# A new order of feed-forward pieces, transposes and one copy in the merged batches of a two-layer transformer kernel

## What was changed

Gate/up pieces 2, 3, 6 and 7 and the first half of the down projection go from behind a step's value product to between its two score products. Two calls of `turn_enc` go from between the score products to behind the value product. On VectorE the third copy of a gate/up piece goes ahead of the last rounding of hidden values. Nothing is added or removed.

```diff
@@ dve_batch0
                 round_gate_up(f, 1)
                 normalise_enc(u)
+                round_gate_up(f, 2)
                 if f:
                     round_hid(f - 1, 3)
-                round_gate_up(f, 2)
                 take_enc(u + 1)
@@ TensorE, units; between the first score product and the second
                     if b and (k, sc) == (1, 2):
                         up0(b - 1, 1)
-                    if (k, sc) == (2, 1):
-                        turn_enc(u - 1)
-                    if b >= 2 and (k, sc) == (2, 2):
-                        down0(b - 2, 1)
-                    if b and (k, sc) == (2, 3):
-                        up0(b - 1, 4)
-                    if b and (k, sc) == (3, 0):
-                        up0(b - 1, 5)
-                    if (k, sc) == (3, 2):
-                        turn_enc(u - 1)
-
-                    if sc < NCH - 1:
-                        scores(u, 2 * sc + 3)
-                    elif u < UNITS - 1:
-                        scores(u + 1, 1)
-                    encoded(u, sc)
-
-                    if b and (k, sc) == (0, 3):
-                        turn_x_b16(b - 1)
-                    if (k, sc) == (1, 2):
-                        turn_enc(u - 1)
                     if b and (k, sc) == (1, 3):
                         up0(b - 1, 2)
                     if b and (k, sc) == (2, 0):
                         up0(b - 1, 3)
                     if b >= 2 and (k, sc) == (2, 1):
                         pe.wait_ge(hid_r_ready, (b - 1) * (FT // 2))
                         pe.wait_ge(gate_up_rounded, (b - 1) * FT + FT // 2)
                         down0(b - 2, 0)
+                    if b >= 2 and (k, sc) == (2, 2):
+                        down0(b - 2, 1)
+                    if b and (k, sc) == (2, 3):
+                        up0(b - 1, 4)
+                    if b and (k, sc) == (3, 0):
+                        up0(b - 1, 5)
                     if b and (k, sc) == (3, 1):
                         up0(b - 1, 6)
                     if b and (k, sc) == (3, 2):
                         up0(b - 1, 7)
+
+                    if sc < NCH - 1:
+                        scores(u, 2 * sc + 3)
+                    elif u < UNITS - 1:
+                        scores(u + 1, 1)
+                    encoded(u, sc)
+
+                    if b and (k, sc) == (0, 3):
+                        turn_x_b16(b - 1)
+                    if (k, sc) == (1, 2):
+                        turn_enc(u - 1)
+                    if (k, sc) in ((2, 1), (3, 2)):
+                        turn_enc(u - 1)
```

More of the change, by code:

```diff
@@ L1426, in _ @@
                         up0(b - 1, 1)
-                    if (k, sc) == (2, 1):
-                        turn_enc(u - 1)
+                    if b and (k, sc) == (1, 3):
+                        up0(b - 1, 2)
+                    if b and (k, sc) == (2, 0):
+                        up0(b - 1, 3)
+                    if b >= 2 and (k, sc) == (2, 1):
+                        pe.wait_ge(hid_r_ready, (b - 1) * (FT // 2))
+                        pe.wait_ge(gate_up_rounded, (b - 1) * FT + FT // 2)
+                        down0(b - 2, 0)
                     if b >= 2 and (k, sc) == (2, 2):
@@ L1434, in _ @@
                         up0(b - 1, 5)
-                    if (k, sc) == (3, 2):
-                        turn_enc(u - 1)
+                    if b and (k, sc) == (3, 1):
+                        up0(b - 1, 6)
+                    if b and (k, sc) == (3, 2):
+                        up0(b - 1, 7)
                     if sc < NCH - 1:
```

## The computation

```python
def _L0_attn_ref(x, ...):          # B, T = 4, 512; 16 heads of 16; 4 key/value heads
    ...
    logits = jnp.einsum('btkgh,bskh->bkgts', q * scale, k)
    probs = jax.nn.softmax(logits.astype(jnp.float32), axis=-1).astype(logits.dtype)
    encoded = jnp.einsum('bkgts,bskh->btkgh', probs, v)
    return jnp.dot(encoded.reshape(B, T, N * H), out_kernel)

def _L0_ffn_ref(x, w_gating, w_linear):   # _qdot: operands rounded to 8 bits, result in bf16
    gate_value = jax.nn.gelu(_qdot(x, w_gating[0]))
    activations = gate_value * _qdot(x, w_gating[1])
    return _qdot(activations, w_linear)

x = _layernorm(x + _L0_attn_ref(x, ...))
x = _layernorm(x + _L0_ffn_ref(x, ...))
x = _layernorm(x + _L1_attn_ref(x, ...))   # a linear attention of 16 heads
x = _layernorm(x + _L1_ffn_ref(x, ...))
```

## The kernel as it stood

| | before |
|---|---|
| median of 3 runs | 1183.59 us |
| the profiled execution | 1182.74 us, span 1180.9 us |
| TensorE busy (span) | 1094.2 us, 93% |
| VectorE busy | 862.5 us, 73% |
| ScalarE busy | 618.6 us, 52% |
| chain that ended last, by engine | PE 59%, DVE 19%, issue 11%, ACT 9% |
| granted TensorE clock, mean | 0.975 |
| first and last exponential of the units | 76.3 us, 264.0 us |

### Its profile

One profiled execution on the slowest core, in us unless ns is written; L12 is line 12 of the kernel. 1 busy time (PEld: TensorE's weight loads), 2 busy tenths in 40 slices (PEclk: granted clock), 3 DMA queues, 4 the chain that ended last, 5 costly groups with the idle time before them and its releaser, 6 DMA issues.

```text
span 1180.9 us, 23793 instructions
## 1 busy us (share of the span) xinstructions
PE 1094.2 (93%) x8763; PEld 694.7 (59%) x8776; DVE 862.5 (73%) x1712; ACT 618.6 (52%) x1860; POOL 89.4 (8%) x64
## 2 busy tenths in 40 slices
PE   5757989897889999999999999999999999999998
PEld 3422333334556676867666866666866767666665
DVE  3767457788788888678888568888568888576446
ACT  3767787875465555145555245555245555333332
POOL 1100000000130000100101000101000100100001
PEclk8879999998999999999999999999999999999999
DMA  2511000201200000000000000000002001000000
GB/s 66 207 36 68 1 32 1 81 32 32 90 1 1 0 0 1 19 2 2 0 0 19 1 1 1 0 0 18 1 1 77 0 0 36 1 19 1 36 36 36
DMA packets 7839, 28.21 MB, mean 24 GB/s; under 512 B 1632, under 2 KB 2656, under 8 KB 6880
## 3 DMA queue, kind: packets, MB, share of 16 engines
q1 hardware_dynamic: 7776, 27.35, 6.4%
HBM read 21.05 MB, written 2.10 MB: 20 GB/s over the span
## 4 chain that ended last, share of the span: by engine, by line
PE 59%; DVE 19%; issue 11%; ACT 9%; DMA 1%; POOL 1%; ACTq 0%; POOLq 0%; DVEq 0%
PE ps L1508 10%; PE ps L1686 7%; PE ps L1822 6%; ACT region_b_sb L568 5%; PE ps L1637 5%; PE ps L1523 5%; DVE region_a_sb L1005 4%; PE ps L1833 3%; PE ps L1620 3%; PE ps L1548 2%; PE ps L1349 2%; DVE region_b_sb L1035 2%; PE ps L1631 2%; ACT region_b_sb L459 2%; DVE region_b_sb L1073 2%
## 5 line engine op out<-in xcount | busy, mean ns | idle before, releaser
L1523 PE MATMUL ps<-region_a_sb 128*128 (+1 forms) x768 | 187.1, 381 | 3.2 <-DVE region_b_sb L969 2.5
L1508 PE MATMUL ps<-region_a_sb 128*128 128x512 f16 x576 | 132.4, 382 | 8.2 <-issue 7.0
L459 ACT ACTIVATE region_b_sb<-ps 128x1024 f32<-128x1024 f32 x128 | 123.1, 1027 | 28.3 <-PE ps L1339 28.2
L532 ACT ACTIVATE region_b_sb<-ps 128x256 f32<-128x256 f32 x128 | 52.0, 406 | 132.3 <-PE ps L1523 132.3
L1523 PEld LDWEIGHTS ps<-region_a_sb 128*128 128x128 f16 x768 | 72.6, 99 | 73.5 <-issue 5.9
L991 DVE RECIPROCAL region_b_sb<-region_b_sb 128x512 f32<-128x512 f32 x32 | 107.3, 3353 | 1.1
L1508 PEld LDWEIGHTS ps<-region_a_sb 128*128 (+1 forms) x576 | 56.2, 99 | 70.5 <-issue 10.6
L386 POOL TENSOR_TENSOR region_b_sb<-region_b_sb,half_sb 128x8 f32<-128x8 f32 x32 | 52.4, 1638 | 575.4 <-DVE region_b_sb L996 575.4
L557 ACT ACTIVATE region_a_sb<-ps 128x128 f32<-128x128 f32 x256 | 67.1, 284 | 43.0 <-PE ps L1637 43.0
L568 ACT ACTIVATE region_b_sb<-ps,region_b_sb 128x64 f32<-128x64 f32 x256 | 78.0, 335 | 15.9 <-DVE region_b_sb L1073 14.7
L1686 PE MATMUL ps<-w_out_sb,region_b_sb 128*128 128x256 f16 x768 | 85.8, 273 | 0.0
(11 more groups left out here) (184 smaller groups left out, 2038.9 us busy)
## 6 DMA issues: line engine op xcount, KB each, us to landing
w_out_sb<-in_w_all SPq DMA_DIRECT2D x16, 448.0 KB, 4.1
xs_sb<-x_sb SPq DMA_DIRECT2D x8, 512.0 KB, 3.4
region_b_sb<-in_w_ff SPq DMA_DIRECT2D x3, 1024.0 KB, 4.8
region_b_sb<-in_x_t SPq DMA_DIRECT2D x4, 512.0 KB, 3.4
x_sb<-in_x SPq DMA_DIRECT2D x1, 2048.0 KB, 7.8
region_b_sb<-in_w_out SPq DMA_DIRECT2D x1, 2048.0 KB, 8.8
region_a_sb<-in_w_ug SPq DMA_DIRECT2D x1, 2048.0 KB, 8.2
out_x<-x_sb SPq DMA_DIRECT2D x3, 512.0 KB, 2.6
```

Source lines behind the costliest of these rows:

```text
L459: nc.scalar.activation(probs[:, s % 4], ps[:, 2 * (s % 2):2 * (s % 2) + 2, :], ACT.Exp).then_inc(exp_done, 1)
L1508: last = nc.tensor.matmul(ps[:, bank, :], columns_of(w, k, p, n * 128, 128), xp[:, k, :], start=(i == 0), stop=(i == len(products) - 1))
L1523: last = nc.tensor.matmul(ps[:, c % 2, :], xp[:, k, c * TOK:(c + 1) * TOK], columns_of(w, k, p, QKS, VG), start=(i == 0), stop=(i == len(p ...
```

## On the chip

The kernel now needs 1.1% more time.

| | before | after |
|---|---|---|
| median | 1183.57 us (4 runs, 1182.83 to 1185.04) | 1196.11 us (4 runs, 1195.23 to 1200.70) |
| the profiled execution | 1182.74 us, span 1180.9 us | 1196.23 us, span 1194.4 us |
| TensorE busy | 1094.2 us | 1096.7 us |
| VectorE busy | 862.5 us | 863.2 us |
| granted TensorE clock, mean | 0.975 | 0.975 |

The kernel became slower by a ratio of 1.0112 (95% interval 1.0085 to 1.0140). TensorE and VectorE have no more work: they are busy for the same time within 2.5 us, while the profiled span is 13.5 us longer. So most of the time went into waits. The last exponential, at the end of the merged batches, starts 10.4 us later.

The account below looks back on a forecast made before the run. The prediction took the chain of waits alternating between TensorE and VectorE as the bound. Delays of 1.3 and net 2.9 us made 4.2 us in each of two batches, 8.4 us, batch 1 about nothing: 1192 us, range 1186 to 1195.

Parts of the forecast that it names:

- about nothing: Merged batch 1: the moves were put at about nothing, beside 4.2 us in each of the last two batches.
- The mechanism inside the last two batches: Batches 2 and 3: TensorE and VectorE alternate in the chain of waits; later residual and normalisation cost 8.4 us together.
- the down projection would be split by the work between its halves: Last two batches: second score product, value product and transposes also lie between the halves; residual comes 1.3 us later.
- the first half was to start 0.6 us earlier: Down projection, last two batches: its first half needs the fourth gate/up copy, put at about 247.8 us; 0.6 us won.
- the earlier copy of the third piece would win nothing for the down projection: Last two batches: fourth copy at about 247.8 us whether the hidden rounding goes before or behind the third copy.
- the third unit's transposes would delay the split by 3.3 us: Last two batches, piece six to weight split: about 5.2 us of work before and in the normalisation, 3.3 us more.
- 0.47 us of this would be given back: Last two batches: the last copy's 0.47 us of waiting behind the split is gone, leaving net 2.9 us.
- 4.2 were forecast: Each of the last two batches: residual 1.3 us later plus net 2.9 us at the third unit's transposes, together 4.2 us.
- only batches 1 to 3 are touched: Scope: only merged batches 1 to 3 change; only the last two have the moved rounding and down projection.
- The rival that the forecast named: Pieces fill TensorE's exponential waits, earlier third copy saves piece three about 1 us; 1.5 us a batch, 1179 us; faster 0.10.

## Looking back

### Why the kernel became slower, and where the prediction was right and wrong

The main cause, outright: in each of the last two merged batches, VectorE now stands idle for 3.29 us ahead of the third unit's normalisation, because TensorE transposes that unit's sums only behind a value product, piece seven and another value product. VectorE keeps its program order, so the weight split and the last copy stand behind that gap, and with them the rest of the batch: from the copy of piece six to that of piece seven it takes 7.08 us instead of 3.69, 6.8 us in the two batches. With the third unit's transposes and pieces six and seven put back in their old places this stretch took 3.69 us again, and the kernel 1187.9 us (the kernel before took 1184.65 us in the same measurement, and the changed kernel 1196.1 us in another, where the kernel before took 1183.57). With these moves alone made in the kernel before, the profile showed the same 7.08 us in both batches, and the median was 1196.7 us. With the transposes alone put back, the kernel took 1191.1 us, and the stretch 4.80 us in the batch whose granted clock was 1.00: so of the 3.39 us a batch, 2.28 us hang on the transposes and 1.11 us on the place of pieces six and seven.

The step of the prediction that failed is its sum outside the last two batches: it put batch 1 at "about nothing" without a reason, and batch 0 and the stretches around the batches at nothing without a word. The runs showed 1.0 us in batch 1 and 3.5 us around the batches in the profiled execution. The mechanism inside the last two batches was right: their 9.0 us alone, on top of 1183.6, would make 1192.6 us, where 1192 us were forecast, in a range of 1186 to 1195, and 1196.1 us measured. Step by step:

- The forecast said that the down projection would be split by the work between its halves, and the residual come 1.3 us later. That was right: it came 1.11 us later in each batch (first copy to residual 17.78 us against 16.67), 2.2 us together. The size was off in one term: the first half was to start 0.6 us earlier, though 248.65 less 247.8 us, the forecast's own figures, makes 0.85; it started 0.78 us earlier. With the first half of the down projection and the second unit's transposes put back the kernel took 1193.95 us, and the 1.1 us were gone.
- That the earlier copy of the third piece would win nothing for the down projection, because the fourth copy stays where it was, was right: the fourth came 10.40 us behind the first against 10.42.
- That the third unit's transposes would delay the split by 3.3 us was right: 6.22 us from the start of piece six to the split instead of 2.84, so 3.38 us.
- That 0.47 us of this would be given back, because the last copy had waited that long behind the split, was wrong. The prediction read the split's length off the chain of waits, where its row is 1.38 us long; VectorE's own timeline has it at 264.53 us with 2.01 us, and the copy followed at once, at 266.46. The chain showed only part of the split's time, and the rest stood there as "issue". The net is 3.39 us, not 2.9.
- So a batch lost 4.50 us where 4.2 were forecast, 9.0 us in the two instead of 8.4. One term was too large by 0.2 us and the other too small by 0.5, so that the sum came this near is luck in part.
- "Batch 1 about nothing" was wrong by 1.0 us, from two sources of about equal size. VectorE idled 3.29 us ahead of the third normalisation there too, with the copy of piece seven behind it; with the transposes and pieces six and seven put back, batch 1 took 28.58 us instead of 29.09. The other half, 0.49 us, came ahead of the fifth copy, in all four kernels that kept pieces two and three and the third copy in their new places, and not in the one without them. Why is open.
- The forecast began by saying that only batches 1 to 3 are touched, and the description of the change puts it between about 126 and 270 us. Both leave out batch 0, where the transposes move too: VectorE idled 2.00 us ahead of the third normalisation, and the last one started at 116.66 us instead of 115.03. From there come the +1.5 us ahead of batch 1. How much of it is the new order stays open: TensorE's granted clock, 1.00 from 107 to 111 us before the change, was 0.51 from 107 to 109 us after it, and with the third unit's transposes put back, at 0.50 from 107 to 111 us, VectorE still idled 2.05 us there.
- The other stretches around the batches came to -0.6 and +1.2 us between the batches and +1.4 us behind the last. Their work is the same. The projection between batches 2 and 3 took 1.4 us longer at a lower granted clock of TensorE, the one between 1 and 2 was 1.7 us shorter at a higher one; for the 1.4 us behind the last the cause is open.

With the 3.5 us around them, the 9.0 and the 1.0 us inside the batches make the 13.5 us by which the profiled span grew; the medians differ by 12.5 us. This is one profiled execution, and the parts around the batches vary. In four other kernels, each with a part of the moves, batch 0 ended later still (last normalisation at 117.1 to 117.5 us), yet the first copy of batch 1 came at 135.3 to 135.8 us, because the projection between them took 3.72 us at the upper clock, where it took 5.94 before the change and 5.46 after it.

The rival that the forecast named (pieces between the score products fill TensorE's waits for exponentials and make the kernel faster) fell: over the last batch, TensorE's matrix multiplies waited for exponentials 0.8 us before and 0.7 us after, so there was next to nothing to fill, and their waits for VectorE's copies of pieces and of the last unit's sums grew from 2.7 to 7.2 us.

That VectorE does not step over what it waits for is seen in the last batch: piece seven was done at 274.02 us and VectorE idle, but it copied it at 278.53, behind the normalisation and the split. The Trainium skill says the same in "DVE: scalar operands, raw-bit mode, write accounting and state across instructions", section 5 ("Flops that outlive an instruction"): VectorE's queue is one in-order queue. By that rule a delayed operand holds back everything written behind its reader; the trace agrees, with 4.5 us from the end of piece seven to its copy.

### What to carry to other kernels

When work moves on one engine, look up on the other engine what waits for it and what is written behind that wait: here transposes of 0.6 us and two pieces, moved by some steps on a busy TensorE, cost 3.39 us a batch, since a split and a copy that needed nothing from the transposes stood behind their reader. Whether VectorE's order, with the last copy ahead of that reader, would have hidden the delay was not tried. Two halves of one product whose reader needs both are worth keeping close together: here the first started 0.78 us earlier, and the reader 1.11 us later. A move without a condition acts wherever the loop passes, here in batch 0 too. And lengths of operations are to be read off an engine's timeline, not off the chain, which shows only the part that counted.

### What the runs showed of the hardware

Long waits went together with a lower granted clock of TensorE; short ones came with either level. Behind batch 2 TensorE's transposes and output projection follow a wait for VectorE's last copy of sums: 0.87 us before, 2.94 us after. The windows around them, before and after (us from the start; then the length, the busy time and instructions of PE, weight load, DVE, ACT and POOL, the granted clock, the share of the DMA engines, GB/s):

```profile
217.60:219.80 2.20, 1.09 (x8) 0.85 (x8) 2.10 (x5) 1.03 (x2) 0.00 (x0) 1.00 0.95 364
219.80:223.60 3.80, 3.72 (x16) 2.96 (x16) 1.47 (x5) 3.77 (x6) 0.00 (x0) 1.00 0.00 1
```

```profile
224.00:227.10 3.10, 1.98 (x9) 1.58 (x9) 2.96 (x7) 1.08 (x2) 0.00 (x0) 0.50 0.67 257
227.10:232.20 5.10, 5.10 (x18) 4.02 (x18) 0.58 (x2) 5.07 (x7) 0.00 (x0) 0.72 0.01 2
```

Before, the clock was at its upper level (2.4 GHz) and the projection of 16 products took 3.72 us; after the longer wait it was at the lower level (1.2 GHz) for the transposes and part of the projection, which took 5.11 us. In the six profiled kernels this projection comes 24 times, once behind each of four batches. Behind the six waits of 2.94 or 3.48 us it took 5.11 to 6.37 us, every time longer than 3.72. Behind the 18 waits of 0.81 to 1.81 us it took 3.72 us ten times and 5.41 to 6.06 us eight times; behind batch 1, for one, it took 5.41 us before the change and 3.72 after it, with waits of 0.81 and 1.01 us. So a short wait does not secure the upper level, and the wait alone does not decide: in batch 0 a value product behind a wait of 2.31 us took 1.06 us in the kernel before, and behind one of 2.33 us it took 1.94 us in the kernel that moved only the third unit's transposes and pieces six and seven. Part of the difference between single executions is of this kind.

The Trainium skill, "TensorE: Matmul & The Clock Gate", Part 1, says that the lower level is the default and that activity releases it. The rows above agree: the granted clock was 0.50 in the window behind the wait and 0.72 in the next, in which TensorE was busy for all 5.10 us.
